# First attention: the maxima of tiles with 128 or 256 keys taken for four heads at once

## The chip, the cores and the metric

One core of one Trainium2 chip. The metric is the device time of one execution in microseconds (us); the kernel before has three runs, 869.64, 872.44 and 872.7 us, median 872.44.

## The reference

Input is x of 2 batches x 1024 tokens x 128 channels. Four blocks follow one another, each added to x: a causal attention with 16 heads of width 8 and rotary embedding (the first attention), a mixture of 8 experts with a shared one, a second attention without a mask, and a block that attends over 64 chosen tokens. Only the first attention is touched:

```python
q = jnp.concatenate([q_c, _apply_rope(q_e, cos, sin)], axis=-1)
k = jnp.concatenate([k_c, _apply_rope(k_e, cos, sin)], axis=-1)
scores = jnp.einsum('bhqd,bhkd->bhqk', q, k) * scale
causal = jnp.tril(jnp.ones((t, t), dtype=bool))
scores = jnp.where(causal[None, None], scores, -jnp.inf)
att = jax.nn.softmax(scores, axis=-1)
y = jnp.einsum('bhqk,bhkd->bhqd', att, v)
```

## The kernel before

The 32 pairs of batch and head are worked through in 8 groups of four heads (`NG = 8`, `G = 4`), one after another; I call one group's turn a period. The kernel is written for each engine by hand with semaphores, and every engine runs its program in order.

Each group passes twice over the scores. The **first pass** needs only the row maxima. A tile is 128 queries (`qt`, 0 to 7); its keys are cut at 512 into a near and a far half (`half` 0 and 1), and under the causal mask a tile has 128 x (qt + 1) keys, the far half beginning with tile 4. A *job* is one tile, one pair of heads and one half. For it PE multiplies queries and keys for the two heads of the pair (`first_job`, L1365, two matmuls in different halves of the array's rows, each into a bank of its own), adds the mask on the diagonal block with four matmuls (L1371), and signals `filled`; DVE then takes the negative maximum of both heads over all keys in one instruction (`row_max`, L1070, into `nmax` or, for the far half, `nmax_far`) and signals `taken`. There are two pairs of banks, used in turn: a job waits for `taken` of the last job but one. Copies of the turned maxima (`max_rows` L1433 on PE, `copy_max` L1082 on DVE) and the output rows (`out_rows` L1442, `normalise` L1089 and L1091) take a place in the same order of banks. When the maxima of four tiles are there, POOL splits them in three bf16 parts (L604 to L610), PE turns them, DVE copies them out and a DMA adds them to the stacked queries.

The **second pass** has ten *steps* in a period (step 0 to 2 for the first 512 queries, step 3 to 9 for the other 512). In a step PE makes the scores with keys along the partitions (`scores`, L1390, masks L1399), ACT takes the exponential (L808), and PE multiplies with the values (`times_values`, L1418).

Both passes are interleaved. During the steps of group n, the first pass of group n + 1 runs. `Plan` makes the order for both attentions: it gives every job a cost of `keys / 128 + 0.5` and deals the jobs out to the steps 0 to 7 in proportion to the width of the steps (`beside`); half of a step's jobs come behind the scores of its first pair of heads, half behind those of its second. The first group's jobs run ahead of the loop (`plan.front`), with DVE's last split parts of the queries and keys (`last_part`, L1043) at the jobs that `LAST_PARTS_AT` names, and the last group's period has no first pass beside it. The second attention's plan is not causal.

## Time and profile before

| what | value |
|---|---|
| median of the three runs | 872.44 us |
| the profiled execution | 873.32 us |
| its span, from the first to the last instruction | 871.5 us |
| mean granted clock of TensorE | 0.916 of full speed |
| the first attention's periods in it | from 74.42 us on, 29.44 us each from the second on |
| ACT and POOL busy | 66% and 16% of the span |
| maxima of the first pass (L1070), both attentions | 448, 283.3 us + 207.9 us |

Times in the profile count from the span's start. The busy time of PE is modelled, since matmuls overlap; two matmuls in different halves of the rows stream side by side, so a group's mean duration is not what it adds to the path. Where a row of the timeline merges several instructions, its x says how many. "Idle before" is the time in which the engine did nothing, with the instruction that ended it.

### The profile page before, as it was taken

What the parts mean: (1) busy time and instruction counts of PE and PEld (TensorE: products, weight loads), DVE (VectorE), ACT (ScalarE), POOL (GpSimd) and SP (SyncE); (2) the same over time, 40 slices, a digit from 0 to 9 for tenths busy, and PEclk for the clock granted to TensorE, in tenths of its full rate; (3) what the DMA queues carried; (4) which work ended last, traced back from release to release, by engine and by line L of the source; (5) the groups of instructions that cost most, each with busy time, mean ns of one, the idle gap of its engine ahead of it and who ended that gap; (6) DMA issues with size and microseconds to landing.
All of it is one profiled execution on the core that took longest, in us unless ns stands there. A gap on an engine that the chain in (4) does not pass through costs nothing.

```text
span 871.5 us, 17680 instructions
## 1 busy us (share of the span) xinstructions
PE 721.6 (83%) x7091; PEld 286.4 (33%) x7097; DVE 690.3 (79%) x1206; ACT 579.2 (66%) x1124; POOL 142.7 (16%) x298
## 2 busy tenths in 40 slices
PE   4958899999999885868677999999999999984474
PEld 4523334433343352433331222222222222323363
DVE  5597787778778645787689999999999999774556
ACT  1232777767776746666654899999989899894031
POOL 6123000000000224133232000000000000114303
PEclk9875999999999977899976999999999999998567
DMA  9690011101100000000741010110101000000001
GB/s 279 212 229 27 4 39 39 41 2 39 39 4 3 3 1 0 1 1 1 220 130 52 3 39 3 38 28 14 39 2 39 3 3 3 3 2 0 1 1 49
DMA packets 25550, 35.68 MB, mean 41 GB/s; under 512 B 5705, under 2 KB 12580, under 8 KB 25124
## 3 DMA queue, kind: packets, MB, share of 16 engines
q1 hardware_dynamic: 25468, 34.55, 14.6%
q8 instruction: 56, 0.92, 0.4%
q14 instruction: 26, 0.21, 0.1%
HBM read 20.52 MB, written 14.02 MB: 40 GB/s over the span
## 4 chain that ended last, share of the span: by engine, by line
PE 45%; DVE 34%; ACT 9%; POOL 5%; issue 4%; DMA 2%; SPq 0%; POOLq 0%; ACTq 0%; another core or an unknown queue 0%; DVEq 0%
PE ps L1418 15%; DVE nmax L1070 13%; DVE nmax_far L1070 10%; PE ps L1390 10%; PE ps L1365 6%; ACT probs L808 4%; PE ps L1335 2%; POOL rstd L555 2%; PE ps L1442 1%; ACT OS L797 1%; PE ps L1399 1%; PE ps L1491 1%; DVE bn L967 1%; DMA X<-x_in 1%; PE ps L1433 1%
## 5 line engine op out<-in xcount | busy, mean ns | idle before, releaser
L808 ACT ACTIVATE probs<-ps 128x512 f32<-128x512 f32 (+1 forms) x832 | 437.9, 579 | 125.7 <-PE ps L1390 66.1
L1070 DVE TENSOR_REDUCE nmax<-ps 128x2 f32<-128x1024 f32 (+3 forms) x256 | 283.3, 1118 | 33.1 <-PE ps L1371 22.2
L1418 PE MATMUL ps<-probs,Vx 128*9 128x256 f32 x3328 | 249.7, 376 | 8.9 <-ACT OS L797 7.6
L1070 DVE TENSOR_REDUCE nmax_far<-ps 128x2 f32<-128x1024 f32 (+2 forms) x192 | 207.9, 1083 | 7.5 <-PE ps L1365 6.2
L1365 PE MATMUL ps<-TK,TQ 48*128 48x512 bf16 (+3 forms) x896 | 167.2, 377 | 35.9 <-DVE nmax L1070 17.9
L1390 PE MATMUL ps<-TQ,TK 51*128 51x512 bf16 (+3 forms) x896 | 160.7, 367 | 7.8 <-ACT probs L808 3.8
L1390 PEld LDWEIGHTS ps<-TQ,TK 51*128 51x128 bf16 x896 | 41.3, 93 | 167.3 <-ACT probs L808 149.1
L1418 PEld LDWEIGHTS ps<-probs,Vx 128*9 128x9 f32 x3328 | 51.6, 88 | 126.1 <-issue 62.9
L604 POOL TENSOR_TENSOR nmax<-nmax,zeros 128x16 bf16<-128x16 f32 x32 | 7.0, 220 | 477.8 <-DVE nmax L1076 411.7
L1365 PEld LDWEIGHTS ps<-TK,TQ 48*128 48x128 bf16 x896 | 44.8, 95 | 82.5 <-DVE nmax L1070 41.6
L1371 PE MATMUL ps<-half_bf 64*128 64x128 bf16 x512 | 37.0, 228 | 0.0
L555 POOL TENSOR_TENSOR rstd<-veps,neg_half 128x4 f32<-128x4 f32 x32 | 33.3, 1042 | 1.6
L1399 PE MATMUL ps<-half_bf 64*128 64x128 bf16 (+1 forms) x384 | 30.9, 238 | 0.0
L1371 PEld LDWEIGHTS ps<-half_bf 64*128 64x128 bf16 x512 | 25.6, 101 | 9.2 <-issue 2.2
L887 ACT ACTIVATE arena<-ps 88x512 bf16<-88x512 f32 x44 | 23.7, 600 | 6.1 <-PE ps L1633 6.0
L1226 DVE TENSOR_TENSOR arena<-XNT,ps 128x512 bf16<-128x512 f32 x22 | 14.8, 678 | 15.7 <-PE ps L1599 13.1
L550 POOL TENSOR_SCALAR veps<-mv 128x4 f32<-128x4 f32 x32 | 9.3, 290 | 107.8 <-DVE mv L970 107.2
L744 ACT ACTIVATE TMP<-ps,shift,rstd 128x128 f32<-128x128 f32 x28 | 10.4, 457 | 23.6 <-POOL shift L559 23.6
L1335 PE MATMUL ps<-XNT,wqk 128*128 128x512 f32 x40 | 22.9, 720 | 2.7 <-DVE wqk L1146 2.2
L1322 PE MATMUL ps<-ident,XN 128*128 128x128 f32 x48 | 10.3, 366 | 17.2 <-DVE XN L977 12.6
L1442 PE MATMUL ps<-ident,OS 128*128 128x128 f32 x128 | 21.4, 291 | 2.9 <-ACT OS L797 1.6
L797 ACT ACTIVATE OS<-ps 128x512 f32<-128x512 f32 x32 | 19.2, 601 | 6.7 <-PE ps L1418 6.7
(227 smaller groups left out, 781.5 us busy)
## 6 DMA issues: line engine op xcount, KB each, us to landing
stack<-arena SPq DMA_DIRECT2D x8, 768.0 KB, 4.0
TQ<-stack SPq DMA_DIRECT2D x32, 192.0 KB, 3.6
TK<-stack SPq DMA_DIRECT2D x32, 192.0 KB, 4.4
stack<-arena SPq DMA_DIRECT2D x8, 512.0 KB, 4.5
stack<-arena SPq DMA_DIRECT2D x8, 256.0 KB, 2.5
arena<-down_in SPq DMA_DIRECT2D x1, 1536.0 KB, 7.4
X<-x_in SPq DMA_DIRECT2D x2, 512.0 KB, 6.4
TMP<-rope_in SPq DMA_DIRECT2D x1, 1024.0 KB, 10.6
```

What stands on the lines that cost most here:

```text
L555: pool.tensor_tensor(rstd[:, t], veps[:, t], neg_half[:, t], ALU.pow).then_inc(done, 1)
L797: act.activation(OS[:, qh, :], bank(VALUE_BANK), ACT.Copy).then_inc(ev, 1)
L808: act.activation(probs[:, s % 2, j, 0:width], ps[:, second_bank(L, n, s, j), 0:width], ACT.Exp, scale=SCALE).then_inc(exps, 1)
L887: ins = act.activation(hrelu[n % SLOTS][:, k, :], src[0:HH, :], ACT.Relu)
L1070: dve.tensor_reduce((nmax, nmax_far)[half][:, par, qt // 4, :, col], ps[:, at:at + 2, 0:plan.keys(jj)], AX.X, ALU.max, negate=True)\
L1335: ins = pe.matmul(ps[:, at + 2 * r + c, :], wqk[L][:, side, r, :], XNT[:, T * b + CW * c:T * b + CW * c + CW], start=True, stop=True)
L1365: ins = pe.matmul(ps[:, at + e, 0:keys], TQ[rows, buf, pair, P * qt:P * qt + P], TK[rows, buf, pair, 512 * half:512 * half + keys], start= ...
L1371: ins = pe.matmul(ps[:, at + e, keys - P:keys], half_bf[rows, x, 0:P], half_bf[rows, x, P:2 * P], start=False, stop=(x == 1))
L1390: ins = pe.matmul(ps[:, second_bank(L, n, s, 2 * pair + e), off:off + 512 - c0], TK[rows, buf, pair, P * kt:P * kt + P], TQ[rows, buf, pai ...
L1399: ins = pe.matmul(ps[:, second_bank(L, n, s, 2 * pair + e), 0:P * blocks], half_bf[rows, x, 0:P], half_bf[rows, x, 2 * P:(2 + blocks) * P] ...
L1418: ins = pe.matmul(ps[32 * j:32 * j + VW, VALUE_BANK, q0:q1], Vx[:, n, kt, j, :], probs[:, s % 2, j, off:off + q1 - q0], start=(first and p ...
L1442: ins = pe.transpose(ps[:, plan.bank_of(what), P * q:P * q + P], OS[:, qh, P * q:P * q + P], ident[:, :])
```

## The change

Tiles whose last half has 128 or 256 keys (tiles 0, 1, 4 and 5) now have one job for both pairs of heads in that half, in place of two. Four scores matmuls fill the two banks, the second pair of heads right behind the first in each bank; the masks of both pairs are added together by four matmuls that are twice as wide, with the mask repeated by a broadcast; and DVE takes the four heads' maxima with one instruction. A period has 20 jobs and not 24. In tiles 4 and 5 this job comes behind the two jobs of the near half. `LAST_PARTS_AT` is moved from (6, 11) to (4, 8), which are the same tiles as before.

```diff
--- before.py
+++ after.py
@@ -52,7 +52,7 @@
 NORM_AT, SECOND_AT = (3, 6), (5, 8)
 LATE = (0, 3)
 XN_AT, GATE_AT = 7, 9
-LAST_PARTS_AT = (6, 11)
+LAST_PARTS_AT = (4, 8)
 JOB_COST = 0.5
 MAX_BANK = (0, 2)
 SECOND_BANK = (4, 5, 7)
@@ -76,11 +76,15 @@
             self.steps = [(qh, [(kt, 0, 0)]) for qh in range(2) for kt in range(KT)]
         self.n = len(self.steps)
 
-        self.jobs = [(qt, pair, half) for qt in range(KT) for pair in range(G // 2)
-                     for half in range(1 if causal and qt < 4 else 2)]
+        self.jobs = []
+        for qt in range(KT):
+            halves = range(1 if causal and qt < 4 else 2)
+            few = [half for half in halves if causal and half == qt // 4 and qt % 4 < 2]
+            self.jobs += [(qt, (pair,), half) for pair in range(G // 2) for half in halves if half not in few]
+            self.jobs += [(qt, (0, 1), half) for half in few]
         self.n_jobs = len(self.jobs)
         self.early = next(i for i, (qt, _, _) in enumerate(self.jobs) if qt == 4)
-        job_cost = [self.keys(jj) // P + JOB_COST for jj in range(self.n_jobs)]
+        job_cost = [len(self.jobs[jj][1]) * self.keys(jj) // P + JOB_COST for jj in range(self.n_jobs)]
         step_cost = [self.width(i) // P for i in range(self.n)]
         free = 2 if causal else 0
         self.late = LATE[0 if causal else 1]
@@ -1063,13 +1067,17 @@
 
                 def row_max(n, jj):
                     what, par = ("job", n, jj), n % 2
-                    qt, pair, half = plan.jobs[jj]
-                    at, col = plan.bank_of(what), 4 * pair + qt % 4
+                    qt, pairs, half = plan.jobs[jj]
+                    at, keys = plan.bank_of(what), plan.keys(jj)
+                    dst = (nmax, nmax_far)[half][:, par, qt // 4].rearrange("p e (r q) -> p e r q", r=2)[:, :, :, qt % 4]
 
                     dve.wait_ge(filled, plan.place[what] + 1)
-                    dve.tensor_reduce((nmax, nmax_far)[half][:, par, qt // 4, :, col],
-                                      ps[:, at:at + 2, 0:plan.keys(jj)], AX.X, ALU.max, negate=True)\
-                        .then_inc(taken, 1)
+                    if len(pairs) == 1:
+                        dve.tensor_reduce(dst[:, :, pairs[0]], ps[:, at:at + 2, 0:keys], AX.X, ALU.max, negate=True)\
+                            .then_inc(taken, 1)
+                    else:
+                        dve.tensor_reduce(dst, ps[:, at:at + 2, 0:2 * keys].rearrange("p e (r k) -> p e r k", r=2),
+                                          AX.X, ALU.max, negate=True).then_inc(taken, 1)
                     if plan.combined(qt // 4) and jj in (plan.early - 1, plan.n_jobs - 1):
 
                         dve.wait_ge(taken, plan.place[what] + 1)
@@ -1352,7 +1360,7 @@
                 def first_job(n, jj):
 
                     what, buf = ("job", n, jj), n % BUFS
-                    qt, pair, half = plan.jobs[jj]
+                    qt, pairs, half = plan.jobs[jj]
                     if jj == 0:
 
                         pe.wait_ge(sem(f"loaded{L}{n % BUFS}"), 64 * (n // BUFS + 1))
@@ -1360,16 +1368,20 @@
 
                         pe.wait_ge(taken, plan.taken_before(what))
                     at, keys, masked = plan.bank_of(what), plan.keys(jj), plan.on_diagonal(jj)
-                    for e in range(2):
-                        rows = slice(64 * e, 64 * e + STACK)
-                        ins = pe.matmul(ps[:, at + e, 0:keys], TQ[rows, buf, pair, P * qt:P * qt + P],
-                                        TK[rows, buf, pair, 512 * half:512 * half + keys], start=True, stop=not masked)
-                    if masked:
-                        for x in range(2):
-                            for e in range(2):
-                                rows = slice(64 * e, 64 * e + 64)
-                                ins = pe.matmul(ps[:, at + e, keys - P:keys], half_bf[rows, x, 0:P],
-                                                half_bf[rows, x, P:2 * P], start=False, stop=(x == 1))
+                    for r, pair in enumerate(pairs):
+                        for e in range(2):
+                            rows = slice(64 * e, 64 * e + STACK)
+                            ins = pe.matmul(ps[:, at + e, keys * r:keys * r + keys],
+                                            TQ[rows, buf, pair, P * qt:P * qt + P],
+                                            TK[rows, buf, pair, 512 * half:512 * half + keys], start=(r == 0),
+                                            stop=not masked, skip_group_check=True)
+                    for x in range(2 if masked else 0):
+                        for e in range(2):
+                            rows = slice(64 * e, 64 * e + 64)
+                            o = ps[:, at + e, 0:len(pairs) * keys].rearrange("p (r k) -> p r k", r=len(pairs))
+                            ins = pe.matmul(o[:, :, keys - P:keys], half_bf[rows, x, 0:P],
+                                            half_bf[rows, x, P:2 * P].unsqueeze(1).to_broadcast([64, len(pairs), P]),
+                                            start=False, stop=(x == 1), skip_group_check=True)
                     ins.then_inc(filled, 1)
 
                 def scores(n, s, pair):
```

On DVE, in a period from the second on, the stretch from the first jobs of steps 0 to 2 to the division in step 4 (the rows of nmax and nmax_far are the maxima, rden and Y the division by the sums; 128x2 is two heads, 128x4 four). Before:

```order
L1070 TENSOR_REDUCE nmax<-ps 128x2 x8
L1089 RECIPROCAL rden<-ps 128x16
L1091 TENSOR_TENSOR Y<-ps,rden 128x4x32
L1070 TENSOR_REDUCE nmax<-ps 128x2
L1070 TENSOR_REDUCE nmax_far<-ps 128x2
L1070 TENSOR_REDUCE nmax<-ps 128x2
L1070 TENSOR_REDUCE nmax_far<-ps 128x2
L1070 TENSOR_REDUCE nmax<-ps 128x2
L1070 TENSOR_REDUCE nmax_far<-ps 128x2
L1070 TENSOR_REDUCE nmax<-ps 128x2
L1070 TENSOR_REDUCE nmax_far<-ps 128x2
L1089 RECIPROCAL rden<-ps 128x16
```

And with the change:

```order
L1079 TENSOR_REDUCE nmax<-ps 128x4 x2
L1076 TENSOR_REDUCE nmax<-ps 128x2 x4
L1097 RECIPROCAL rden<-ps 128x16
L1099 TENSOR_TENSOR Y<-ps,rden 128x4x32
L1076 TENSOR_REDUCE nmax<-ps 128x2 x2
L1079 TENSOR_REDUCE nmax_far<-ps 128x4
L1076 TENSOR_REDUCE nmax<-ps 128x2 x2
L1079 TENSOR_REDUCE nmax_far<-ps 128x4
L1097 RECIPROCAL rden<-ps 128x16
```

Big and small maxima took turns in steps 3 and 4; now two big ones stand together, and one of four heads behind them. Ahead of the division the eight jobs of tiles 0 to 3 are six.

On PE, the same place, steps 3 and 4 (TK,TQ is the first pass, TQ,TK the second; half_bf the masks; probs,Vx the values). Before:

```order
L1390 MATMUL ps<-TQ,TK 128x512 x2
L1365 MATMUL ps<-TK,TQ 128x512 x2
L1365 MATMUL ps<-TK,TQ 128x128 x2
L1371 MATMUL ps<-half_bf 128x128 x4
L1390 MATMUL ps<-TQ,TK 128x512 x2
L1365 MATMUL ps<-TK,TQ 128x512 x2
L1365 MATMUL ps<-TK,TQ 128x128 x2
L1371 MATMUL ps<-half_bf 128x128 x4
L1418 MATMUL ps<-probs,Vx 9x256 x4
L1390 MATMUL ps<-TQ,TK 128x512 x2
L1365 MATMUL ps<-TK,TQ 128x512 x2
L1365 MATMUL ps<-TK,TQ 128x256 x2
```

And with the change:

```order
L1402 MATMUL ps<-TQ,TK 128x512 x2
L1374 MATMUL ps<-TK,TQ 128x512 x4
L1402 MATMUL ps<-TQ,TK 128x512 x2
L1374 MATMUL ps<-TK,TQ 128x128 x4
L1382 MATMUL ps<-half_bf 128x256 x4
L1430 MATMUL ps<-probs,Vx 9x256 x4
L1402 MATMUL ps<-TQ,TK 128x512 x2
L1374 MATMUL ps<-TK,TQ 128x512 x4
L1430 MATMUL ps<-probs,Vx 9x256 x4
L1402 MATMUL ps<-TQ,TK 128x512 x2
L1374 MATMUL ps<-TK,TQ 128x256 x4
L1382 MATMUL ps<-half_bf 128x2x128 x4
```

Behind the first scores of a step come two big jobs without a mask, and behind the second scores one merged job with its masks; it was one big and one small job each.

On DVE, ahead of the loop (L1043, later L1047, is the last split part; nmaxT the copy of the turned maxima). Before:

```order
L1070 TENSOR_REDUCE nmax<-ps 128x2 x6
L1043 TENSOR_TENSOR arena<-rest,arena 128x1024
L1070 TENSOR_REDUCE nmax<-ps 128x2 x3
L1070 TENSOR_REDUCE nmax_far<-ps 128x2
L1082 COPY nmaxT<-ps 48x128
L1070 TENSOR_REDUCE nmax<-ps 128x2
L1043 TENSOR_TENSOR arena<-rest,arena 128x1024
```

And with the change:

```order
L1079 TENSOR_REDUCE nmax<-ps 128x4 x2
L1076 TENSOR_REDUCE nmax<-ps 128x2 x2
L1047 TENSOR_TENSOR arena<-rest,arena 128x1024
L1076 TENSOR_REDUCE nmax<-ps 128x2 x4
L1090 COPY nmaxT<-ps 48x128
L1047 TENSOR_TENSOR arena<-rest,arena 128x1024
```

The first six jobs are four, and the copy of the turned maxima now follows a big job, not the small far job of tile 4.

## Rows read from the trace of the kernel before

**Rows 1.** The page's first part: engine, busy us, share of the span, instructions.

```profile
PE 721.6 (83%) x7091; PEld 286.4 (33%) x7097; DVE 690.3 (79%) x1206; ACT 579.2 (66%) x1124; POOL 142.7 (16%) x298
```

**Rows 2.** Stretches, two periods: length, busy us of PE, PEld, DVE, ACT, POOL, granted clock, DMA.

```profile
144.73:174.17 29.44, 26.95 (x379) 11.26 (x380) 23.11 (x31) 20.93 (x43) 1.75 (x9) 1.00 0.13 30
174.17:203.61 29.44, 26.96 (x380) 11.28 (x380) 23.11 (x31) 20.94 (x43) 1.75 (x9) 1.00 0.13 30
```

**Rows 3.** Stretches, inside the period from 174.17 to 203.61.

```profile
175.34:183.02 7.68, 6.44 (x72) 2.35 (x76) 7.17 (x12) 4.82 (x10) 0.00 (x0) 1.00 0.00 0
183.02:192.45 9.43, 8.80 (x116) 3.09 (x110) 9.02 (x11) 7.00 (x14) 0.00 (x0) 1.00 0.02 4
...
195.73:203.61 7.88, 7.54 (x141) 4.08 (x138) 6.19 (x8) 6.13 (x14) 0.08 (x1) 1.00 0.44 106
```

**Rows 4.** Timeline of DVE, steps 3 to 5 of that period: start, us, engine, what.

```profile
175.34 1.23 DVE L1070 TENSOR_REDUCE nmax<-ps 128x2 f32<-128x1024 f32 x1
176.48 0.41 DVE L1070 TENSOR_REDUCE nmax_far<-ps 128x2 f32<-128x256 f32 x1
177.06 1.23 DVE L1070 TENSOR_REDUCE nmax<-ps 128x2 f32<-128x1024 f32 x1 [0.16 <-PE ps L1365]
...
179.91 0.68 DVE L1070 TENSOR_REDUCE nmax_far<-ps 128x2 f32<-128x512 f32 x1
180.51 1.22 DVE L1070 TENSOR_REDUCE nmax<-ps 128x2 f32<-128x1024 f32 x1
181.64 0.68 DVE L1070 TENSOR_REDUCE nmax_far<-ps 128x2 f32<-128x512 f32 x1
182.47 0.26 DVE L1089 RECIPROCAL rden<-ps 128x16 f32<-128x16 f32 x1 [0.15 <-PE ps L1442]
...
183.02 1.23 DVE L1070 TENSOR_REDUCE nmax<-ps 128x2 f32<-128x1024 f32 x1
```

**Rows 5.** Timeline of PE in the same period, steps 3 to 5 and step 0.

```profile
176.62 0.56 PE L1365 MATMUL ps<-TK,TQ 48*128 48x512 bf16 x4 [0.47 <-DVE nmax L1070]
...
177.02 0.28 PE L1371 MATMUL ps<-half_bf 64*128 64x128 bf16 x4
...
177.23 0.62 PE L1418 MATMUL ps<-probs,Vx 128*9 128x256 f32 x8
...
177.78 0.39 PE L1390 MATMUL ps<-TQ,TK 51*128 51x512 bf16 x2
...
181.78 0.66 PE L1442 MATMUL ps<-ident,OS 128*128 128x128 f32 x4 [0.18 <-DVE nmax L1070]
...
191.31 0.38 PE L1399 MATMUL ps<-half_bf 64*128 64x256 bf16 x4
...
196.09 0.23 PE L1365 MATMUL ps<-TK,TQ 48*128 48x128 bf16 x2
...
196.15 0.29 PE L1371 MATMUL ps<-half_bf 64*128 64x128 bf16 x4
...
196.26 0.23 PE L1365 MATMUL ps<-TK,TQ 48*128 48x128 bf16 x2
...
196.94 0.39 PE L1390 MATMUL ps<-TQ,TK 51*128 51x512 bf16 x2 [0.33 <-ACT probs L808]
```

**Rows 6.** Groups by shape, DVE's maxima, whole span: xcount, busy us, mean ns.

```profile
L1070 DVE TENSOR_REDUCE nmax<-ps 128x2 f32<-128x512 f32 x16 | 10.3, 687 | 3.7 <-PE ps L1371 3.7
...
L1893 DVE TENSOR_REDUCE smax<-TMP 128x4 f32<-128x512 f32 x4 | 2.7, 686 | 0.1
```

**Rows 7.** Stretches, before the loop and at its start.

```profile
51.37:67.40 16.03, 8.98 (x78) 3.24 (x75) 15.14 (x19) 7.07 (x11) 2.99 (x5) 0.56 0.84 233
...
74.42:84.07 9.65, 8.81 (x91) 4.38 (x87) 6.46 (x11) 4.34 (x8) 6.91 (x13) 0.50 0.01 3
```

**Rows 8.** Chain of waits before the loop, one piece: start us, us, what.

```profile
55.36 1.13 DVE arena L1043
```

**Rows 9.** Groups by shape, PE's single matmul of 128 columns (column maxima turned), whole span.

```profile
L1433 PE MATMUL ps<-ident_bf,nmax 128*128 128x128 bf16 x32 | 7.3, 229 | 10.3 <-DVE nmax_far L1070 6.4 <-POOL nmax L610 3.5 <-DVE nmax L1070 0.4
```

## The prediction

> **What bounds the kernel now.** I read the page first. TensorE (PE) is busy 83% of the span and VectorE (DVE) 79% [rows 1], so the page's shares don't say which of the two sets the time: each must bound in some stretch. The chain of waits confirms it, since it goes back and forth between PE lines and the maxima of the first pass (L1070). The edit is in the first attention, so I cut that into its periods. A period is the work for one group of four heads. From the second on they repeat: the two cut here take 29.44 us each and hold the same work to 0.01 us [rows 2].
>
> One such period, cut by the view of stretches, has two halves of different kind [rows 3]. From 175.34 to 192.45 (steps 3 to 7) DVE is busy for 7.17 of 7.68 us and then 9.02 of 9.43. From 195.73 to 203.61 (steps 0 to 2 of the next period) DVE has 1.7 us to spare of 7.88 and PE only 0.34. So **a period is DVE's from step 3 to step 7, and PE's from step 8 to step 2**. ACT has 1.75 us or more to spare in each of these stretches.
>
> The DVE half shows how the time is lost [rows 4]. A maximum over 512 keys holds DVE for 1.14 us when the next one is ready (175.34 to 176.48), though its own row says 1.23: the next starts 0.09 before its end. One over 256 keys holds it 0.60 (179.91 to 180.51). One over 128 keys lasts 0.41, by the same overlap 0.33 if the next were ready. It isn't: three times in this stretch DVE sits idle, by 0.16, 0.16 and 0.15, and each time the overlap of 0.08 is lost as well. The reason is in PE's rows [rows 5]. The bank of the 512-key maximum is released at 175.34 + 1.23 = 176.57, PE starts to fill it at 176.62, and DVE starts on it at 177.06: **a bank comes back 0.49 us after its release**, and the 128-key maximum that DVE does meanwhile is shorter than that.
>
> **The change part by part.**
>
> *Steps 3 to 5, every period.* Now: 4 x 1.14 + 2 x 0.33 + 2 x 0.60 + 0.55 for the division by the sums (182.47 to 183.02) = 6.97, and 7.68 is measured [rows 3, 4]; the 0.71 between are the three waits, 3 x (0.16 + 0.08). Afterwards two big maxima come first and one merged one behind them: 4 x 1.14 + 0.60 (two heads of 128 in each of two banks, 512 columns) + 1.14 (1024 columns) + 0.55 = 6.85. Work falls by 0.12, and the three waits go if PE is in time. Is it? Every maximum of these steps now holds DVE for 0.60 or more, longer than the 0.49 of a refill, so only PE's other work can delay it. The tightest place is the first job of step 4. By the times of now: PE starts step 3's merged job at 176.62 and has 0.11 of scores and 0.21 of masks in it, then the values (0.55, and 0.10 for the change from masks: 177.02 to 177.23 less 0.11) and the next second-pass scores (0.21 for 512 columns), so it is free at 177.80 [rows 5]; the bank it needs is back at 176.48 + 1.23 + 0.05 = 177.76. DVE could start on that job 0.44 later, at 178.24; it gets through the merged maximum at 176.48 + 1.14 + 0.60 = 178.22. It just holds. The third wait, at 182.47, is for the four transposes of the output, 0.69 from PE's start to DVE's [rows 4, 5]. They wait for the bank before last, which is released when the 1.14 us merged maximum begins, so that covers them. Of the 0.83 that this makes I take **0.8 us a period**; the ends are 0.12 (all waits stay) and 0.83.
>
> *Does a maximum over four pieces cost more?* No such row writes nmax, but the last stage has maxima over 4 x 128 elements: 686 ns, where 2 x 256 take 687 [rows 6]. So columns count, not pieces. I take no extra; the far end is two more of what one piece pays beside its columns (0.41 - 256 x 0.00106 = 0.14 for two pieces), +0.14 for each merged maximum.
>
> What one maximum less saves is also read here: 1.14 for 1024 columns and 0.60 for 512 leave 0.06 that does not scale, and that is the 0.12 of work above. The Trainium skill puts it higher (Perfetto Trace Analysis, Optimizing Scalar/DVE Operations: about 125 ns of overhead for a DVE instruction on PSUM). By it the two merges of steps 3 to 5 would save 0.25 a period, and the time would be about 0.9 us lower; the spacing of the rows is less than that, and it decides.
>
> *Steps 0 to 2, PE's half.* 16 mask matmuls fewer in a period, but each of the remaining ones is twice as wide. Four masks of 128 columns take 0.11 us (196.15 to 196.26) and the two score matmuls before them 0.06 [rows 5]: two streams and one stream of 128 columns at 2.4 GHz, 0.053 each, nothing on top. Merged, four of 256 columns take 0.21. PE gains nothing, and weight loads are hidden behind it. The first 384-key job moves from step 1 to step 0; that is the same work in the same half. The merged jobs hold their banks longer (0.68 and 1.22, not 0.42 and 0.69), so the third job of step 0 may come 0.1 late; PE waits 0.33 for ACT there anyway (196.94) [rows 5]. I take 0, ends -0.1 and +0.1 a period.
>
> *The stretch before the loop.* Its jobs run with nothing beside them, and DVE bounds: 15.14 busy of 16.03 us from the first maximum to tile 6's first [rows 7]. Afterwards DVE needs 0.60 + 1.14 (tiles 0, 1) + 2 x 0.86 (384 keys) + 4 x 1.14 (tiles 2, 3, and tile 4's near half) + 2 x 1.13 (the last split parts, L1043 [rows 8], moved from in front of jobs 6 and 11 to in front of 4 and 8: the same places) + 0.21 (copy) + 0.60 + 2 x 1.14 + 1.14 = 14.51. The first maximum starts 0.16 later, as its job has four heads' masks. That leaves 1.36; I take 1.3, with one short wait left. But the loop's first steps run at a granted clock of 0.50 (1.2 GHz) until 84.07, PE busy 8.81 of 9.65 us [rows 7]. If the clock rises at the same moment, 1.3 us more of that stretch is half lost: 0.65 is left. Ends 0 (it rises 1.3 later) and 1.95 (2.6 earlier).
>
> *Queues.* The order on SP, POOL and ACT is the same; the waits there start earlier with DVE's results and have slack (the copied maxima are on chip several us before the steps that need them). The second attention's plan has no such tiles and stays as it is.
>
> *Sum.* The last of the eight periods has no first pass beside it. The stretch before the loop and the first period: 0.65 + 0.8 = 1.45; six more at 0.8 = 4.8; together **6.3 us**. The profiled execution took 873.32 us, 0.9 above the median of 872.44. So 867.0 against the one, 866.1 against the other; I say 866.5.
>
> **The rivals.**
>
> *The waits move and stay.* A merged job gives its bank back later, and in step 4 I have no margin. If PE is late by as much as now, only work is saved: 0.12 x 7 and some 0.3 ahead of the loop, 1.1 us: 871.3. For it: PE works in strict order and has values, scores and the wait for ACT between the jobs. Against: a merged maximum lasts 0.68 or 1.22, and the waits of now all stand behind one that lasts 0.41 or before transposes. The Trainium skill has a rule for this side (Perfetto Trace Analysis, Optimizing Scalar/DVE Operations: if DVE is not saturated but causes bubbles on other engines, breaking instructions up may let work complete sooner), which would speak against merging. The rows here agree only in part: DVE is saturated in steps 3 to 7, and there the short instructions are what it waits behind.
>
> *Slower: masks over two pieces at a stride.* The merged masks read one operand twice (a broadcast) and write two pieces. If these didn't overlap, each would cost what a single 128-column matmul shows, 229 ns from start to end [rows 9]: four are 0.92 instead of 0.21, +0.71 a job. Steps 0 to 2 hold two such jobs, +1.42 a period on PE, and steps 3 to 5 have 1.24 of PE's time free now and 0.4 after the change, so they would lose their gain too: about 1.6 x 7 = 11, 884. From about 0.3 a job on, the change is slower than no change. Against it: four masks of 256 columns exist in the second pass (191.31), and they take 0.38 from the first's start to the last's end where four of 128 take 0.28 [rows 5], which is the time of the further columns and no more; they are not broadcast, though.
>
> **How the numbers follow.** Forecast 0.76, waits stay 0.17, slow masks 0.07. Runs differ by 3 us (869.64 to 872.7), and a change of under 0.5%, 4.4 us, can't be told from none. So faster means below 868.1. The forecast is 1.6 us below that and would land above it in few cases: faster 0.71, same 0.22 (the second case and the forecast's upper edge), slower 0.07. The range goes from 862.0 (866.1 less 1.3 for a clock that rises earlier and less the 2.8 by which the lowest run lies below the median) to 871.0, which takes in half of the waits staying; it leaves out the slow masks and some of the second case.
>
> **What would show it.** In the changed profile: a period of 28.65 us, not 29.44, and steps 3 to 5 at 6.85 to 6.95; merged maxima of 0.68 and 1.22; no idle time of DVE behind a merged maximum in steps 3 to 5; the loop's first scores 1.3 us earlier than 74.42; steps 8 to 2 unchanged; four merged masks in 0.21. It is wrong if DVE's idle time in steps 3 to 5 stays at 0.15 or more in three places, if the masks take over 0.3, or if the period shrinks and the time comes back behind the attention, where the granted clock changes often.

## The result and the profile after

The changed kernel takes **858.44 us** (median of four executions, 856.89 to 858.88); the kernel before, run beside it, 871.04 (four, 868.74 to 872.7). The ratio is 0.986, with a 95% interval of 0.984 to 0.989. Over all executions of the study the two unchanged kernels have means of 859.0 us (15 executions) and 870.0 us (55): 11.1 us less, interval 9.8 to 12.3. The forecast was 866.5, so the sign was right and the gain nearly twice as large as foretold; the time lies below the range.

The page's first part after, with the columns of [rows 1]; the profiled execution took 858.88 us, its span is 857.1, its mean granted clock 0.929:

```profile
PE 710.9 (83%) x6969; PEld 277.3 (32%) x6969; DVE 686.4 (80%) x1174; ACT 579.0 (68%) x1124; POOL 142.6 (17%) x298
```

DVE has 32 instructions fewer (4 in each of 8 groups) and is busy 3.9 us less. PE is busy 10.7 us less with nearly the same columns; the stretches below show where.

I cut both executions at the same events: the first maximum, the first division by the sums (L1089 before, L1097 after), then the divisions that end the repeating periods, the first attention, the part between the attentions, and the second attention. The view of stretches, kernel before:

```profile
51.37:94.14 42.77, 31.05 (x305) 12.64 (x302) 37.03 (x45) 17.55 (x32) 11.00 (x22) 0.64 0.36 101
94.14:270.80 176.66, 161.76 (x2270) 67.64 (x2270) 138.63 (x186) 125.62 (x252) 10.52 (x48) 1.00 0.11 26
270.80:316.41 45.61, 40.58 (x494) 17.75 (x492) 25.46 (x76) 31.61 (x65) 6.81 (x13) 0.96 0.01 3
316.41:493.17 176.76, 132.28 (x662) 56.17 (x668) 136.01 (x279) 108.09 (x212) 52.32 (x80) 0.85 0.17 50
493.17:786.96 293.79, 277.03 (x2938) 70.59 (x2936) 275.57 (x376) 262.00 (x487) 17.29 (x64) 1.00 0.07 16
786.96:871.50 84.54, 43.37 (x293) 37.51 (x293) 46.90 (x173) 22.39 (x59) 24.94 (x48) 0.70 0.05 13
```

And after:

```profile
54.17:93.37 39.20, 29.37 (x272) 11.24 (x267) 35.85 (x37) 17.39 (x32) 11.02 (x22) 0.65 0.35 110
93.37:263.72 170.35, 159.75 (x2172) 66.28 (x2172) 135.71 (x163) 125.35 (x252) 10.57 (x48) 1.00 0.12 27
263.72:308.49 44.77, 39.40 (x492) 17.52 (x492) 25.49 (x77) 31.62 (x65) 6.83 (x13) 1.00 0.01 3
308.49:482.13 173.64, 130.07 (x668) 53.46 (x668) 136.18 (x280) 108.12 (x212) 52.38 (x80) 0.86 0.17 51
482.13:775.90 293.77, 277.02 (x2938) 70.54 (x2936) 275.58 (x376) 261.96 (x487) 17.36 (x64) 1.00 0.07 16
775.90:857.10 81.20, 39.56 (x293) 33.88 (x293) 46.79 (x173) 22.41 (x59) 24.65 (x48) 0.75 0.05 14
```

The first two stretches are where the change acts: 42.77 to 39.20 and 176.66 to 170.35. Of PE's 10.7 us less, 3.8 are in the tail, which the change doesn't touch, where the mean granted clock was 0.75 and not 0.70. The second attention is the same to 0.02 us. The part between the attentions (176.76 and 173.64) and the tail (84.54 and 81.20) differ too, but executions of one and the same kernel differ there as much: four of the kernel before have 172.5 to 179.2 and 79.8 to 84.6, four of the changed one 173.6 to 176.6 and 81.2 to 84.6, each with its share of time at the low clock. Ahead of the first maximum lie 48.5 to 54.2 us, which scatter as well. The third stretch (45.61 and 44.77) wanders too, from 44.8 to 45.7 in four profiles of the kernel before. So this one pair shows 14.4 us between the spans, and the change accounts for the first two stretches of it, 9.9 us.

**The period** went from 29.44 [rows 2] to 28.39 us. One of them, then three stretches (steps 3 to 5, the rest of the maxima up to step 7's, steps 0 to 2):

```profile
150.44:178.83 28.39, 26.62 (x364) 11.05 (x362) 22.62 (x28) 20.88 (x43) 1.76 (x8) 1.00 0.15 32
172.22:179.12 6.90, 6.05 (x64) 2.19 (x68) 6.87 (x10) 5.15 (x11) 0.00 (x0) 1.00 0.01 2
179.12:188.55 9.43, 8.80 (x116) 3.08 (x110) 9.02 (x10) 6.68 (x14) 0.00 (x0) 1.00 0.01 3
191.87:200.61 8.74, 8.70 (x136) 4.44 (x136) 6.52 (x8) 6.42 (x15) 0.88 (x4) 1.00 0.45 93
```

Steps 3 to 5 need 6.90 where they needed 7.68, the next stretch 9.43 as before [rows 3]. For steps 0 to 2, cut from their first scores to the first maximum of step 3, the row of the kernel before is this:

```profile
195.76:204.78 9.02, 8.65 (x144) 4.52 (x144) 6.70 (x10) 6.47 (x15) 0.88 (x4) 1.00 0.39 92
```

9.02 became 8.74. PE's busy time is the same there (8.65 and 8.70), and its idle time shrank from 0.37 to 0.04.

DVE's timeline in steps 3 to 5, after (start, us, engine, what; x2 is two instructions in one row):

```profile
172.22 2.36 DVE L1076 TENSOR_REDUCE nmax<-ps 128x2 f32<-128x1024 f32 x2
174.49 0.68 DVE L1079 TENSOR_REDUCE nmax_far<-ps 128x4 f32<-128x512 f32 x1
175.14 2.36 DVE L1076 TENSOR_REDUCE nmax<-ps 128x2 f32<-128x1024 f32 x2
177.41 1.22 DVE L1079 TENSOR_REDUCE nmax_far<-ps 128x4 f32<-128x1024 f32 x1
178.54 0.25 DVE L1097 RECIPROCAL rden<-ps 128x16 f32<-128x16 f32 x1
178.83 0.29 DVE L1099 TENSOR_TENSOR Y<-ps,rden 128x128 f32<-128x128 f32 x1
179.12 1.23 DVE L1076 TENSOR_REDUCE nmax<-ps 128x2 f32<-128x1024 f32 x1
```

No row has idle time before it, where [rows 4] show three waits. The merged maxima last 0.68 and 1.22, as two heads over as many columns did.

PE's timeline, steps 3 to 5 and step 0:

```profile
173.50 0.29 PE L1374 MATMUL ps<-TK,TQ 48*128 48x128 bf16 x4 [0.47 <-DVE nmax L1076]
173.63 0.38 PE L1382 MATMUL ps<-half_bf 64*128 64x256 bf16 x4
173.94 0.62 PE L1430 MATMUL ps<-probs,Vx 128*9 128x256 f32 x8
174.49 0.39 PE L1402 MATMUL ps<-TQ,TK 51*128 51x512 bf16 x2
174.72 0.90 PE L1374 MATMUL ps<-TK,TQ 48*128 48x512 bf16 x4
...
192.20 0.29 PE L1374 MATMUL ps<-TK,TQ 48*128 48x128 bf16 x4
192.31 0.40 PE L1382 MATMUL ps<-half_bf 64*128 64x256 bf16 x4
192.53 0.40 PE L1374 MATMUL ps<-TK,TQ 48*128 48x256 bf16 x4
192.75 0.40 PE L1382 MATMUL ps<-half_bf 64*128 64x256 bf16 x4
193.05 0.39 PE L1402 MATMUL ps<-TQ,TK 51*128 51x512 bf16 x2
...
193.50 0.34 PE L1374 MATMUL ps<-TK,TQ 48*128 48x384 bf16 x2
```

The four merged masks take 0.22 (192.31 to 192.53), four of 128 columns took 0.11 [rows 5]. At 193.05 the second scores of step 0 follow without the wait of 0.33 that stood before them in [rows 5]. They start 1.18 us behind the first scores, as in the kernel before (196.94 - 195.76), so ACT is no earlier; the time is now filled by the merged job of tile 1 (192.53). In the kernel before tile 1's first job came only behind the second scores:

```profile
197.28 0.27 PE L1365 MATMUL ps<-TK,TQ 48*128 48x256 bf16 x2
```

**Before the loop and at its start**, to set beside [rows 7]:

```profile
54.17:68.69 14.52, 8.19 (x59) 2.62 (x54) 14.52 (x16) 6.91 (x11) 3.00 (x5) 0.56 0.83 257
75.69:83.28 7.59, 7.27 (x71) 3.60 (x69) 5.58 (x8) 3.26 (x6) 5.03 (x10) 0.50 0.02 4
83.28:86.00 2.72, 2.72 (x55) 1.39 (x54) 2.21 (x2) 1.87 (x5) 2.11 (x3) 1.00 0.03 5
```

The stretch to tile 6's first maximum is 14.52 and DVE is busy in all of it (16.03 and 15.14 before). The loop's first scores stand 75.69 - 54.17 = 21.52 behind the first maximum, 23.05 before: 1.53 earlier. The third row shows the granted clock at 1.00 from 83.28 on, 29.11 us behind the first maximum; before it rose 84.07 - 51.37 = 32.70 behind it. **TensorE stays 27.3 us at 1.2 GHz here, not 30.7**, so more of the loop's first period runs at the full clock.

### The profile page after: what moved, and what is told of

Its sections match the earlier page's. It is cut to its first block, busy times and chain, and to the rows that moved or that the text cites. A ratio compares the mean times of both kernels' runs of the same rounds, so it can differ in the third digit from the quotient of the medians.

```text
span 857.1 us, 17398 instructions
## 1 busy us (share of the span) xinstructions
PE 710.9 (83%) x6969; PEld 277.3 (32%) x6969; DVE 686.4 (80%) x1174; ACT 579.0 (68%) x1124; POOL 142.6 (17%) x298
## 4 chain that ended last, share of the span: by engine, by line
PE 44%; DVE 35%; ACT 9%; POOL 5%; issue 4%; DMA 2%; SPq 0%; POOLq 0%; ACTq 0%; DVEq 0%
PE ps L1430 15%; DVE nmax L1076 13%; PE ps L1402 10%; DVE nmax_far L1076 10%; PE ps L1374 6%; ACT probs L812 4%; PE ps L1343 2%; POOL rstd L559 2%; DVE nmax_far L1079 2%; DMA X<-x_in 1%; ACT OS L801 1%; PE ps L1411 1%; DVE bn L971 1%; PE ps L1503 1%; PE ps L1382 1%
## 5 line engine op out<-in xcount | busy, mean ns | idle before, releaser
L1076 DVE TENSOR_REDUCE nmax<-ps 128x2 f32<-128x1024 f32 (+1 forms) x224 | 266.4, 1199 | 13.2 <-PE ps L1374 7.7
L1076 DVE TENSOR_REDUCE nmax_far<-ps 128x2 f32<-128x1024 f32 (+1 forms) x160 | 190.4, 1190 | 7.5 <-PE ps L1374 6.3
L1374 PE MATMUL ps<-TK,TQ 48*128 48x512 bf16 (+3 forms) x896 | 163.5, 376 | 33.3 <-DVE nmax L1076 14.4
L1382 PE MATMUL ps<-half_bf 64*128 64x128 bf16 (+1 forms) x384 | 32.4, 248 | 0.0
L1411 PE MATMUL ps<-half_bf 64*128 64x128 bf16 (+1 forms) x384 | 30.8, 238 | 0.0
L1079 DVE TENSOR_REDUCE nmax<-ps 128x4 f32<-128x512 f32 (+1 forms) x16 | 14.7, 955 | 15.3 <-PE ps L1382 15.3
L1343 PE MATMUL ps<-XNT,wqk 128*128 128x512 f32 x40 | 22.9, 718 | 3.8 <-DVE wqk L1154 3.3
L748 ACT ACTIVATE TMP<-ps,shift,rstd 128x128 f32<-128x128 f32 x28 | 10.4, 459 | 22.2 <-POOL shift L563 22.2
L788 ACT ACTIVATE arena<-full 128x1024 bf16<-128x1024 f32 x8 | 8.5, 1057 | 21.6 <-DVE full L1062 21.4
```

The source lines that it names most:

```text
L1076: dve.tensor_reduce(dst[:, :, pairs[0]], ps[:, at:at + 2, 0:keys], AX.X, ALU.max, negate=True)\
L1079: dve.tensor_reduce(dst, ps[:, at:at + 2, 0:2 * keys].rearrange("p e (r k) -> p e r k", r=2), AX.X, ALU.max, negate=True).then_inc(taken, 1)
L1343: ins = pe.matmul(ps[:, at + 2 * r + c, :], wqk[L][:, side, r, :], XNT[:, T * b + CW * c:T * b + CW * c + CW], start=True, stop=True)
L1374: ins = pe.matmul(ps[:, at + e, keys * r:keys * r + keys], TQ[rows, buf, pair, P * qt:P * qt + P], TK[rows, buf, pair, 512 * half:512 * ha ...
L1382: ins = pe.matmul(o[:, :, keys - P:keys], half_bf[rows, x, 0:P], half_bf[rows, x, P:2 * P].unsqueeze(1).to_broadcast([64, len(pairs), P]), ...
L1411: ins = pe.matmul(ps[:, second_bank(L, n, s, 2 * pair + e), 0:P * blocks], half_bf[rows, x, 0:P], half_bf[rows, x, 2 * P:(2 + blocks) * P] ...
```

## The experiments

Theory A: the gain is the forecast's three waits, and besides it a wait of PE in step 0 that goes when the 384-key job is moved, and a clock that rises earlier. The rivals: the order of the jobs alone gives the gain; the moved job alone does; the rest lies in places the change doesn't touch.

A time without a note is the median of 4 to 10 executions.

| kernel | time, us | period | first maximum to first division | of it at 1.2 GHz |
|---|---|---|---|---|
| before, four profiles | 870.0 (mean of 55) | 29.44 | 42.5 to 42.8 | 30.7, all four |
| change, four profiles | 859.0 (mean of 15) | 28.39 | 37.9 to 39.2 | 27.3, 27.3, 23.9, 23.9 |
| far halves alone | 862.43 | 28.67 | 41.33 | 30.7 |
| tiles 0 and 1 alone, three profiles | 866.81 | 29.18 | 41.91, 40.32, 40.27 | 30.7, 27.3, 27.3 |
| change, 384-key job back | 863.0 (one) | 28.78 | 37.86 | 23.9 |
| before, 384-key job ahead | 872.39 (one) | 29.94 | 42.48 | 30.7 |
| before, new order unmerged | 876.42 (one) | 30.72 | 43.87 | 30.7 and 3.4 more |
| change, long front, two profiles | 861.53, 864.51 (one each) | 28.39 | 39.65, 39.16 | 27.3, 23.9 |
| before, short front, two profiles | 867.9, 870.39 (one each) | 29.45 | 42.08, 42.44 | 30.7, both |
| change and two jobs moved | 852.81 | 27.31 | 38.76 | 27.3 |

**Both kernels again.** The change, four executions:

> The changed kernel once more, for what varies between executions of one kernel. Theory A (the gain beyond the forecast is 0.28 us a period in steps 0 to 2, plus a clock that rose earlier relative to the work, and the rest is where the granted clock happens to fall in the stages behind the first attention): the periods are 28.39 again and steps 3 to 5 take 6.90; the stages around the attention (before the first maximum 54.2, between the attentions 173.6, behind the second 80.9) differ from these by 1 to 3 us each, one way or the other. Rival C (the shorter attention itself makes the later stages shorter): they repeat within 0.5 us.

859.21 us (855.74 to 862.8), ratio 0.985 (0.981 to 0.990). The kernel before against itself:

> The kernel before once more. Both: periods of 29.44, steps 3 to 5 at 7.68, time 869 to 873. Theory A: before the first maximum 51.4, between the attentions 176.8, behind the second 84.3 wander by 1 to 3 us each and overlap with those of the changed kernel. Rival C: they repeat within 0.5 us, and the stages behind the attention stay some 3 us longer each than with the change.

870.14, ratio 0.999 (0.996 to 1.002). Rival C fell: between the attentions the change took 173.64 us and now 175.60, the kernel before 176.76 and now 172.49. Later, on another chip, the change six times and once more, and the kernel before twice:

> The changed kernel again, for what its measured gain of 12 us holds beyond the 9.8 us that the two traces show in the first attention. Theory A (the rest is where the low clock falls in the other stages, and has no sign): the time from the first maximum to the first division is 39.2 with 27.3 us of low clock, six periods take 170.35; between the attentions 172 to 180 and behind the second 80 to 85, each going with its own time at the low clock at about 0.35 us for 1 us; over more rounds the gain moves from 12 towards 10. Theory F (the clock rises earlier only by chance in the first stretch): the low clock ahead of the first division lasts 30.7 us in about half of these executions.

> The same kernel, one more execution: as for the look before it.

> The kernel before, one more execution. Theory A: 30.7 us of low clock between the first maximum and the first division, 42.5 to 42.8 us for that stretch, 176.7 for six periods; between the attentions and behind the second the same spread as the changed kernel. Theory F: 27.3 us of low clock in about half of the executions.

> The same kernel, one more execution: as for the look before it.

859.86 (855.97 to 861.37), ratio 0.990 (0.986 to 0.993), and 859.05; the kernel before 868.69 and 866.42. The periods repeat to 0.02 us in all of them. The time at 1.2 GHz around the loop's start is 30.7 in each profile of the kernel before and less in each of the change; its two new profiles had 23.9 and 37.9 us to the first division, not the 27.3 and 39.2 expected.

**Only the far halves of tiles 4 and 5 merged.**

```diff
-LAST_PARTS_AT = (4, 8)
+LAST_PARTS_AT = (6, 10)
...
-            few = [half for half in halves if causal and half == qt // 4 and qt % 4 < 2]
+            few = [half for half in halves if causal and half == qt // 4 and qt % 4 < 2 and qt >= 4]
```

> Only the far halves of tiles 4 and 5 are merged; tiles 0 and 1 keep two jobs each, and step 0 keeps its four jobs. Theory A: steps 3 to 5 take 6.90 as with the whole change, steps 0 to 2 take 9.02 as before; the period is 28.66. Seven periods at 0.78 and about 0.9 ahead of the loop: 6.4 us under the kernel before, plus what the clock does. Rival B (the maxima of tiles 0 and 1 are what shortens the period, by fewer mask matmuls on PE): the period is above 29.

862.43 (860.71 to 863.18), ratio 0.990 (0.987 to 0.994).

**Only tiles 0 and 1 merged**, with the later steps' jobs as they were before.

```diff
-LAST_PARTS_AT = (4, 8)
+LAST_PARTS_AT = (4, 9)
...
-            few = [half for half in halves if causal and half == qt // 4 and qt % 4 < 2]
+            few = [half for half in halves if causal and half == qt // 4 and qt % 4 < 2 and qt < 4]
...
+        if causal:
+            self.beside[3].insert(0, self.beside[2].pop())
```

> Only tiles 0 and 1 are merged; the far halves of tiles 4 and 5 keep one job for each pair in the old order, and steps 3 to 7 hold the same jobs as before. Theory A: steps 3 to 5 take 7.68 with the three waits of DVE, steps 0 to 2 take 8.74; the period is 29.16, and the time 2 to 4 us under the kernel before, with about 0.5 of it ahead of the loop. If the two parts don't add up (0.78 and 0.28), the sum of the two periods' gains differs from 1.05.

866.81 (863.25 to 869.42), ratio 0.995 (0.993 to 0.998). A period of each, far halves first:

```profile
150.63:179.31 28.68, 26.58 (x372) 11.12 (x370) 22.81 (x30) 20.95 (x43) 1.75 (x8) 1.00 0.14 31
```

```profile
151.37:180.56 29.19, 27.03 (x372) 11.22 (x370) 22.94 (x29) 20.89 (x42) 1.76 (x8) 1.00 0.14 31
```

The gains are 29.44 - 28.67 = 0.77 and 29.44 - 29.18 = 0.26; together they give 1.03 of the 1.05 measured. The parts add up: 0.8 in steps 3 to 5, a quarter of a microsecond in steps 0 to 2.

**The moved job.** With the change, the 384-key job (tile 2, first pair) goes back to step 1:

```diff
+        if causal:
+            self.beside[1].insert(0, self.beside[0].pop())
```

> The whole change, but the first 384-key job of tile 2 is dealt to step 1 again, where the kernel before has it; 20 jobs, merged masks and all else as with the change. Theory A (step 0 to 2 lost 0.28 because that job fills PE's wait for ACT in step 0): the wait in step 0 is back, steps 0 to 2 take 9.0, the period is 28.6 to 28.7. Rival B (fewer mask matmuls save PE's time): the period stays at 28.39. The low clock ahead of the first division lasts 27.3 us if the earlier rise comes from the shorter stretch before the loop, 30.7 if from the dense step 0.

The period is 28.78, 0.39 longer; steps 0 to 2 take 9.13. PE in step 0 shows why:

```profile
189.43 0.40 PE L1384 MATMUL ps<-half_bf 64*128 64x256 bf16 x4
190.16 0.39 PE L1404 MATMUL ps<-TQ,TK 51*128 51x512 bf16 x2 [0.34 <-ACT probs L814]
...
190.50 0.38 PE L1376 MATMUL ps<-TK,TQ 48*128 48x256 bf16 x4
```

The wait of 0.34 for ACT behind tile 0's merged masks is back, and tile 1's merged job (190.50) stands behind the second scores. `Plan` puts the larger half of a step's jobs ahead of the second scores: one of two, but two of three. So it is not the 384-key job that runs in the wait. In the change that job starts at 193.50, behind the second scores; but as a third job in step 0 it brings tile 1's ahead of them, into the wait. Merging alone makes these steps 0.11 *longer* than before (9.13 against 9.02), and the move takes off 0.39. The clock was low for 23.9 us here, where 27.3 or 30.7 had been expected: the moved job isn't what makes it rise earlier. The mirror image, the kernel before with that job moved ahead into step 0 and 24 jobs kept:

```diff
+        if causal:
+            self.beside[0].append(self.beside[1].pop(0))
```

> The kernel before with 24 jobs, and only the dealing changed: the first 384-key job goes to step 0, as the change has it. Theory A, if the move alone is what counts: steps 0 to 2 take 8.75 and the period is 29.16. Rival D (the move pays only because merging has left step 0 with three jobs: five jobs in step 0 must wait in turn for the two pairs of banks): the period is 29.44 or longer, and PE waits for maxima of 128 and 256 keys in step 0.

29.94, half a microsecond longer than before. Step 0 now has five jobs, three of them ahead of the second scores (168.60), and on PE they wait for the two pairs of banks:

```profile
168.37 0.28 PE L1367 MATMUL ps<-TK,TQ 48*128 48x256 bf16 x2 [0.35 <-DVE nmax L1072]
...
168.60 0.38 PE L1392 MATMUL ps<-TQ,TK 51*128 51x512 bf16 x2
...
169.56 0.34 PE L1367 MATMUL ps<-TK,TQ 48*128 48x384 bf16 x2 [0.23 <-DVE nmax L1072]
```

So it takes both: with the merge two jobs stand ahead of the second scores, one for each pair of banks; without it they are three, and the third waits 0.35 for a bank where PE waited 0.33 for ACT.

**The order without merging.** The kernel before with the jobs of tiles 4 and 5 in the change's order, each still for two heads.

```diff
-        self.jobs = [(qt, pair, half) for qt in range(KT) for pair in range(G // 2)
-                     for half in range(1 if causal and qt < 4 else 2)]
+        self.jobs = []
+        for qt in range(KT):
+            halves = range(1 if causal and qt < 4 else 2)
+            last = [half for half in halves if causal and half == qt // 4 and qt % 4 < 2]
+            self.jobs += [(qt, pair, half) for pair in range(G // 2) for half in halves if half not in last]
+            self.jobs += [(qt, pair, half) for pair in range(G // 2) for half in last]
```

> The kernel before with 24 jobs, but in tiles 4 and 5 the two near jobs come first and the two far ones behind them, unmerged: the order of the change without its merging. Theory A (a wait goes only where the maximum done meanwhile lasts longer than the 0.49 us of a refill): two maxima of 128 keys in a row, 0.33 each, cover less than one did, so waits of DVE of 0.15 and more stay, and steps 3 to 5 take 7.5 or more. Rival E (the order alone removes the waits): 7.0 or less.

876.42, period 30.72. DVE, steps 3 to 5:

```profile
180.80 0.95 DVE L1074 TENSOR_REDUCE nmax_far<-ps 128x2 f32<-128x256 f32 x2
182.42 2.36 DVE L1074 TENSOR_REDUCE nmax<-ps 128x2 f32<-128x1024 f32 x2 [0.67 <-PE ps L1369]
...
186.93 0.26 DVE L1093 RECIPROCAL rden<-ps 128x16 f32<-128x16 f32 x1 [0.76 <-PE ps L1446]
```

Two short maxima in a row leave PE no time to refill: 0.67 and 0.76 of idle time stand behind them. Not all of the 1.28 that a period loses is the order's, though. The mean granted clock of these periods is 0.94, not 1.00: in each of them it falls to 1.2 GHz, in the middle of these steps. This run, then the kernel before's third big maximum:

```profile
178.53:182.42 3.89, 2.54 (x30) 0.87 (x30) 3.12 (x6) 2.45 (x6) 0.00 (x0) 1.00 0.00 0
182.66:186.08 3.42, 3.24 (x30) 0.99 (x30) 3.33 (x4) 1.90 (x4) 0.00 (x0) 0.50 0.00 0
```

```profile
178.77 1.23 DVE L1070 TENSOR_REDUCE nmax<-ps 128x2 f32<-128x1024 f32 x1 [0.16 <-PE ps L1365]
```

Up to the third big maximum the clock is full, and the maxima before it take 3.89 in this order, 178.77 - 175.34 = 3.43 in the kernel before, and 175.14 - 172.22 = 2.92 with the change. There the order alone loses 0.46 and merging gains 0.51, so it is the merged instruction that brings the gain. How the other 0.8 of the loss divides between waits and clock is not shown.

**What makes the clock rise earlier?** Two things could: the stretch before the loop is shorter, or the loop's first steps hold PE busier. The change with the first maximum of tile 7 taken twice, in the first group alone:

```diff
+                    if L == 0 and n == 0 and jj == plan.n_jobs - 4:
+                        dve.tensor_reduce(dst[:, :, pairs[0]], ps[:, at:at + 2, 0:keys], AX.X, ALU.max, negate=True)\
+                            .then_inc(sem("twice"), 1)
+                        dve.wait_ge(sem("twice"), 1)
```

> The change, with the first maximum of tile 7 taken twice in the first group's first pass only (about 1.2 to 1.4 us more before the loop, the periods untouched). Theory F, the shorter stretch before the loop makes the clock rise earlier: TensorE's clock stays at 1.2 GHz for 30.7 us again, and the first division comes 42 us or more behind the first maximum. Theory D, the denser first steps of the loop make it: 27.3 or 23.9 us at the low level as in the change, and the first division about 39 to 40.5 us behind the first maximum. Both: periods of 28.39 us.

> The same kernel as in the first of these four, a second execution: the same numbers by each theory.

And the kernel before with three of the first group's maxima taken over half of their keys:

```diff
-                                      ps[:, at:at + 2, 0:plan.keys(jj)], AX.X, ALU.max, negate=True)\
+                                      ps[:, at:at + 2, 0:256 if L == 0 and n == 0 and pair == 0 and half == 0 and qt in (4, 6, 7)
+                                         else plan.keys(jj)], AX.X, ALU.max, negate=True)\
```

> The kernel before with three of the first group's maxima (tiles 4, 6 and 7, first pair, near half) taken over 256 of their 512 keys: up to 1.6 us less before the loop, no other instruction touched; the subtracted maximum is then not the true one for some rows of that group. Theory F: 27.3 or 23.9 us at 1.2 GHz and the first division 38 to 39.5 us behind the first maximum. Theory D: 30.7 us at 1.2 GHz as in the kernel before, and the first division 41 to 42 us behind the first maximum. Both: periods of 29.45 us.

> The same kernel as in the second of these four, a second execution: the same numbers by each theory.

The long front puts the loop's first scores 22.8 us behind the first maximum in both executions (21.5 with the change, 23.05 to 23.3 before); still the clock is low for 27.3 and 23.9 us only. The short front missed its aim in size: the banks and not the maxima set the pace, so it came out 22.93 and 22.63, not the 21.5 intended. But at the same 22.6 to 22.9 its clock is low for 30.7, both times. From the loop's first scores to the rise, long front (two rows, the second behind the rise):

```profile
72.60:78.32 5.72, 5.41 (x53) 2.87 (x49) 4.62 (x7) 2.60 (x5) 3.37 (x8) 0.50 0.00 0
78.32:81.00 2.68, 2.68 (x48) 1.26 (x50) 2.09 (x2) 2.01 (x5) 2.37 (x4) 1.00 0.04 7
```

Short front:

```profile
72.92:81.29 8.37, 7.53 (x79) 4.11 (x77) 5.76 (x10) 3.32 (x7) 5.74 (x11) 0.50 0.01 2
```

PE is busy 5.41 of 5.72 us in the one and 7.53 of 8.37 in the other. The kernel with only tiles 0 and 1 merged has the first steps of the change and a front of 22.7; its one profile had 30.7, so it ran twice more:

> The kernel that merges only tiles 0 and 1, executed again: its steps 0 to 2 are those of the change, its stretch before the loop is only 0.5 us shorter than before. If the denser first steps alone make the clock rise earlier, at least one of these two executions has 27.3 or 23.9 us at 1.2 GHz and its first division 39.5 to 40.5 us behind the first maximum. If the merged far halves of tiles 4 and 5 are needed too, both have 30.7 us and about 41.9.

> The same kernel as in the run before this one, a further execution: the same numbers by each theory.

27.3 both times, and 866.65 and 868.34 us. Over all profiles, the eleven with tiles 0 and 1 merged have 27.3 (six), 23.9 (four) and 30.7 (one); the nine without have 30.7, all nine. At fronts of 22.6 to 22.9 us the kernels without the merge had 30.7 each time and those with it less in four of five, so the length of the front doesn't decide; the merged jobs of tiles 0 and 1 go with the earlier rise. That they work by keeping PE busier fits the rows, but no run varied PE's work alone. The kernel with only tiles 0 and 1 merged gives a price too: 41.91 to the first division with 30.7 us at 1.2 GHz, 40.32 and 40.27 with 27.3: **1.6 us for 3.4 us less at the low clock**. It isn't fixed: from 27.3 to 23.9 the change gained 1.25 (39.2 to 37.9), the long front only 0.5 (39.65 to 39.16).

**A version that beats both.** The rows after the change leave a period DVE's from step 3 to 7 and PE's elsewhere. So one job goes from step 3 to step 2, the last one from step 7 to step 8, and the turned maxima of the second four tiles follow from step 8 to step 9.

```diff
+        if causal:
+            self.beside[2].append(self.beside[3].pop(0))
+            self.beside[8] = [self.beside[7].pop()]
...
-        self.max1_at = self.n - free
+        self.max1_at = self.n - 1 if causal else self.n - free
```

> A further step beyond the change: the first near job of tile 4 is dealt to step 2 and the last far job of tile 7 to step 8, so that DVE has 14 jobs less two in steps 3 to 7, and the second set of maxima is turned in step 9. Theory A (steps 3 to 7 are DVE's, and DVE is idle in steps 8 to 2): the period falls from 28.39 to between 27.3 and 27.9, since DVE's half loses two maxima of 1.13 and PE's half gains their scores and masks, 0.21 and 0.32, and a later turn of the maxima; the time is 3 to 7 us under the changed kernel. If PE already bounds steps 3 to 7 with the merged jobs, the period stays within 0.3 of 28.39.

852.81 us (851.47 to 854.8), ratio to the kernel before 0.981 (0.975 to 0.986); the mean, 852.98, is 6.0 below that of the change. One period:

```profile
172.38:199.69 27.31, 26.16 (x364) 10.99 (x362) 22.70 (x28) 20.77 (x43) 1.76 (x8) 1.00 0.16 32
```

27.31, 1.08 less than 28.39. DVE has the same work (22.70 and 22.62); it is spread over more of PE's time. One wait came with it, behind the merged maximum of tile 4, where the change has none (PE's row, then DVE's):

```profile
195.58 0.60 PE L1377 MATMUL ps<-TK,TQ 48*128 48x512 bf16 x4
196.00 2.36 DVE L1079 TENSOR_REDUCE nmax<-ps 128x2 f32<-128x1024 f32 x2 [0.39 <-PE ps L1377]
```

PE filled that bank only from 195.58 on, with values and second-pass scores before it. So a maximum that lasts longer than a refill isn't enough by itself: PE has to be free to refill in time.

## Why the prediction was wrong in its size

**Right:** *Steps 3 to 5.* 0.8 a period was forecast, 7.68 - 6.90 = 0.78 measured, and 0.77 with that part alone. The work was to be 6.85; the remaining 0.05 stands in one place: the first merged maximum holds DVE 0.65 (174.49 to 175.14), not 0.60, at the spot where "It just holds" was written. PE fills the bank for the next one from 174.72 on, 2.50 behind the first maximum of these steps; 2.46 was reckoned. The merged maxima cost nothing for their four pieces (0.68 and 1.22); the row that the prediction took this from, smax<-TMP, reads SBUF and not the score banks, so these are the first to show it. The third wait is gone too. The fixed part of a maximum, 0.06 by the spacing of [rows 4], also holds: 6.85 of work rests on it. The Trainium skill's 125 ns (Perfetto Trace Analysis, Optimizing Scalar/DVE Operations) would make that work 0.13 less, and the row has 6.90; the trace doesn't agree with it.

**Right:** *The stretch before the loop, its work.* 1.3 was taken and 1.51 measured (16.03 - 14.52). Of the 0.2 between, 0.16 was taken off for a later first maximum, which lies ahead of this stretch, and the rest for one short wait that didn't come.

**Wrong, the term of steps 0 to 2.** The sentence was "The first 384-key job moves from step 1 to step 0; that is the same work in the same half", with a total of 0 and ends of 0.1. The work is the same, but PE had a hole in it: 0.33 for ACT in step 0 [rows 5], which the prediction quoted as what would hide a late job. It overlooked that a third job in step 0 shifts the order: tile 1's merged job goes ahead of the second scores, into the hole, and its scores and masks run there for nothing. With the job back in step 1 the steps take 9.13, with it 8.74. The forecast's +0.1 for jobs held longer was right as well (9.13 against 9.02), though the late job is the second one of 384 keys, not the third of step 0. So the steps became 0.11 longer and 0.39 shorter: 0.28 a period gained, where 0 was forecast.

**Wrong, the clock.** "If the clock rises at the same moment, 1.3 us more of that stretch is half lost: 0.65 is left". It doesn't rise at the same moment: 31.7 to 32.7 us behind the first maximum in the kernel before, 24.5 to 29.1 with the change. First maximum to first division went from 42.64 (mean of four) to 38.54 (mean of four): 4.1, where 1.45 was forecast. The two halves of the change, each in a profile that kept the 30.7 us, gained 42.64 - 41.33 = 1.3 and 42.64 - 41.91 = 0.7 there. That makes an estimated 2.0 for the work, somewhat above the forecast, and 2.1 on average for the earlier clock; the estimate is good to some 0.3, the scatter of such a stretch. The range did take in a gain by the clock, but only 1.3, and bound to the length of the stretch. What went with the earlier rise is the merge in the first steps; why it does so stays open.

The sum by what was measured: 4.1 + 6 x 1.05 = 10.4, with 6.3 forecast. The difference of 4.1 is 2.65 from the first stretch and 1.5 from the six periods. Of the 11.1 us between the means 0.7 is left, less than their interval.

**The rivals** fell. *The waits move and stay* needed idle time behind the merged maxima: none is there. *Slow masks* needed 0.92 for four masks; they take 0.22. The Trainium skill's rule on breaking instructions up (Perfetto Trace Analysis, Optimizing Scalar/DVE Operations) is for a DVE that isn't saturated but causes bubbles on other engines. In steps 3 to 5 DVE is saturated, and the run with the same order and small instructions shows which way it goes here: 3.89 against 2.92 us up to the third big maximum, both at the full clock.

Of what the prediction named as signs, the period (28.65) and "steps 8 to 2 unchanged" were wrong, and the others right: steps 3 to 5 at 6.90, maxima of 0.68 and 1.22, no idle time, masks of 0.22, first scores 1.53 earlier (1.3 said).

## What to carry to other kernels

Where two engines hand a small number of banks to and fro, an instruction shorter than the time of a refill (0.49 us here) can cost a wait, so merge small jobs until each lasts longer than that, and see that the engine that refills is free. When an edit moves a job to another step, ask which jobs change their place by it and what the engine was waiting for at the old and the new place: work in a hole is free, as long as no more jobs stand there than there are banks. Where the granted clock is low at the start of a stage, don't assume that it rises at a fixed moment: cost the stage for more than one.

## What the hardware showed unexpectedly

The time at 1.2 GHz around the loop's start was 30.7, 27.3 or 23.9 us in 20 profiles. The first division came 0.5 to 1.6 us earlier with each 3.4 us less. It was the merge of tiles 0 and 1 that went with the value, and with it PE's busy time, PE busy 0.90 to 0.92 of the time from the loop's first scores to the rise without the merge and 0.94 to 0.99 with it; a front made 1.3 us longer brought no 30.7 back. These are readings of this kernel, not a rule. Why one of the three profiles with tiles 0 and 1 merged kept 30.7, with PE busy 0.97, stays open. The other stretches at the low clock, between the attentions and in the tail, vary by several us from one execution to the next of the same kernel; they and not the change make up the rest of any single pair's difference.
